# Outer products of two token tiles summed apart, over 64 rows each in turn and into different PSUM banks, with the weights placed by one product and fewer marks

## The chip, the cores and the metric

The kernel runs on one core of one Trainium2 chip. The metric is the device time of one execution in microseconds, as the median of several runs. The profile is of one more execution, and its times are counted from the start of its span.

## What is computed

A decoder block on x (32 x 56 tokens, 128 channels): self attention with rotary positions, cross attention over 1500 context rows per batch entry, and an expert layer with product keys. Only the last is touched. It takes 1792 tokens and reads, cut to what matters:

```python
q = (xn @ w_q.T).reshape(b, s, 2, NH, KD).transpose(2, 0, 1, 3, 4)
sim = jnp.einsum('pbnhd,hkpd->pbnhk', q, keys_p)          # two sets of 32 keys, 8 heads
scores, idx = jax.lax.top_k(sim, K)                       # best 8 of each set
all_scores = (scores[0][..., :, None] + scores[1][..., None, :]).reshape(b, s, NH, K * K)
sc, pk = jax.lax.top_k(all_scores, K)                     # best 8 pairs per head
indices = jnp.take_along_axis(all_idx, pk, axis=-1)
wd = down[indices]
hmid = jnp.einsum('bnd,bnhkd->bnhk', inputs, wd)
hmid = jax.nn.sigmoid(sc) * jax.nn.gelu(hmid, approximate=False)
wu = up[indices]
return jnp.einsum('bnhk,bnhkd->bnd', hmid, wu)
```

So each token picks 8 experts in each of 8 heads, 64 in all, out of 1024, and each pick has a weight.

## The kernel before, in words

The expert layer comes last. It works on seven "duos", each of two tiles of 128 tokens (t = 0 and 1). For a tile the 64 picks of a token are 64 rows, so the 128 partitions hold both tiles: rows 0 to 63 are the picks of tile 0, rows 64 to 127 those of tile 1. An expert number is split in u (128 values) and v (8 values). All experts' hidden values are computed densely (`hidden`, ScalarE's `gelus`), and the picks turn into a dense matrix of weights per token: `spread` sums, for token n of both tiles, an outer product of "which u" (`pick_u`, 128 columns, the stationary operand) with "which v, times the weight" (`placed`, the moving operand). The weight is kept as two half-precision parts, so each token takes two matmuls (`b_hi`, `b_lo`) that accumulate. Since both tiles share the 128 rows, `placed` has 16 columns, 8 for each tile, with zeros where a row belongs to the other tile. A duo is 128 tokens x 2 parts = 256 matmuls into banks 0 to 3, 32 tokens a bank.

The engines' programs are written by hand, with counting semaphores, and each engine runs its own in order:

- VectorE, `duo(i)`: `best_keys(i + 1, 0)` (top 8 of both key sets, candidates, top 8 of these), `parts(i)` (waits for `ew_copied`), `mark(i + 1, 0)`, `picks(i)` (makes `pick_v`, `eu8`, `placed` and 14 of the 16 slices of `pick_u`, and at its end counts `picks`), then `best_keys(i + 1, 1)` and `mark(i + 1, 1)`. `mark` compares the winning positions with the numbers 0 to 19 of the 20 candidates (`hit`).
- GpSimd: `numbers` and `experts` (multiplies `hit` by the candidates' expert numbers `cexp`), and `mix` (weights times hidden values).
- TensorE, `duo(i)`: `weight_transpose(i)`, key scores, `expert_transposes(i)` (20 matmuls that sum and turn `hit`), `hidden(i + 1)`, `gather(i - 1)`, key scores, `spread(i)`, which waits for `picks`.
- ScalarE: copies `expert_transposes`' result (`ew_copied`), the hidden values, two slices of `pick_u`, the sigmoid of the weights, and the four banks of `spread` into `act_w` (`mix_copies`, for the last duo VectorE does this with the product by the hidden values).

So `spread(i)` starts when VectorE ends `picks(i)`, and VectorE meets its result again only in `parts(i + 1)`, by way of `expert_transposes(i + 1)`, which stands behind `spread(i)` on TensorE. In the last duo `picks`, `spread`, the products and `gather` follow one another with nothing beside them.

Of the kernel before, what the change touches and what calls it, by code (L numbers as in the profile page):

```python
# [40 lines left out]
TILE = 128  # L41
# [6 lines left out]
SPANS = ((0, 1, 8, 0), (1, 1, 4, 8), (2, 2, 2, 12), (4, 4, 1, 16))  # L48
LN_EPS = 1e-5
# [48 lines left out]
def decoder_block(nc, x, zeros, ctx, ctx_t, pack_a, pack_b, pack_q, out):  # L98
# [3 lines left out]
    with ExitStack() as stack:  # L102
# [105 lines left out]
        placed = sb("placed", [128, 2 * V, TILE], F32)  # L208
        parts16 = placed[:, :, :].rearrange("p v n -> p (v n)").bitcast(F16).rearrange("p (v n w) -> p v n w", v=2 * V, w=2)
# [86 lines left out]
        def _(pool):  # L296
# [33 lines left out]
            ch.did(nc.gpsimd.iota(iota_c[:, :, :], pattern=[[1, NCAND], [0, HK]], base=0, channel_multiplier=0))  # L330
            ch.did(nc.gpsimd.tensor_copy(ident16[:, :], ident))
            ch.wait()
            pool.sem_inc(s["iota_done"], 1)


            def numbers(i, t):
# [7 lines left out]
                for a0, na_, nb_, at in SPANS:  # L344
# [83 lines left out]
        def _(act):  # L428
# [157 lines left out]
            def mix_copies(i, b0, b1):  # L586
                for b in range(b0, b1):
                    act.wait_ge(s["bank_spread"], 4 * i + (b + 1))
# [74 lines left out]
        def _(dve):  # L663
# [279 lines left out]
            def mark(i, t, but=0):  # L943
                ch.wait(but)
                if after(i, 1):
# [3 lines left out]
                    hit[:, :, t, :], pos[:, t].rearrange("p (o h) k -> p o (h k)", o=1).to_broadcast([128, NCAND, HK]),  # L949
                    iota_c[:, :, :], ALU.is_equal).then_inc(s["hit_ready"], 1)  # L950
# [12 lines left out]
            def picks(i):  # L963
# [26 lines left out]
            for t in range(2):  # L990
                best_keys(0, t)
                mark(0, t)
# [8 lines left out]
            for i in range(DUOS - 1):  # L1001
# [4 lines left out]
            last4 = hit[:, :, 1, :].rearrange("p c (h k) -> p c h k", h=NH)  # L1006
            nc.vector.tensor_tensor(last4, last4, cexp[:, :, 1, :].rearrange("p c (h o) -> p c h o", o=1).to_broadcast([128, NCAND, NH, TOPK]),
                                    ALU.mult).then_inc(s["expert_ready"], 1)
# [7 lines left out]
            for b in range(4):  # L1016
                dve.wait_ge(s["bank_spread"], 4 * (DUOS - 1) + b + 1)
                for t in range(2):
                    n0 = (DUOS - 1) * 2 * TILE + t * TILE + b * 32
                    last = nc.vector.scalar_tensor_tensor(  # L1020
                        act_w[:, t, :, b * 32:(b + 1) * 32], bank(b).rearrange("p (n t v) -> p t v n", t=2, v=V)[:, t], 1.0 / W_UP,
                        gelu[:, :, n0:n0 + 32], ALU.mult, ALU.mult)
# [409 lines left out]
```

## Time and profile before

| | |
|---|---|
| median of 3 runs | 441.94 us (441.4 to 442.98) |
| the profiled execution | 441.58 us, its span 439.80 us |
| self attention | about 0 to 110 us |
| cross attention | about 110 to 240 us |
| expert layer | about 245 to 440 us, a duo every 24.6 us |
| instructions of the expert layer's `spread` | 1792 matmuls, at L1331 and L1332 |

A row of a timeline begins with the start in us and the duration in us, then the engine, the line of the kernel, the operation and its operands. Where several instructions are merged ("x16"), the duration is that from the first start to the last end. "PE" is TensorE, "DVE" VectorE, "ACT" ScalarE, "POOL" GpSimd. A note in square brackets is the idle time before the row and what ended it.

### The profile page before, as it was taken

The numbers are of one execution on the slowest core, as the hardware profiler recorded it, in microseconds if no ns is written. First come the engines' busy times: TensorE is split into PE (matmuls) and PEld (weight loads), VectorE is DVE, ScalarE is ACT, GpSimd is POOL, SyncE is SP. The second block draws the span as 40 slices with busy tenths as digits, with TensorE's granted clock in tenths as the row PEclk, the third lists the DMA queues.
The fourth block names the chain that finished last, engine by engine and source line by source line (L and its number), as shares of the span: only waits on it lengthen the run. The fifth ranks groups of instructions, "written<-read, shape, count | busy, mean of one in ns | idle before, by whom it ended". The sixth has DMA issues, their size and how long they took to land. (4 is left out here: it accounts for less than half of the span.)

```text
span 439.8 us, 12970 instructions
## 1 busy us (share of the span) xinstructions
PE 387.4 (88%) x4861; PEld 294.7 (67%) x4861; DVE 340.7 (77%) x1645; ACT 201.0 (46%) x376; POOL 106.7 (24%) x157
## 2 busy tenths in 40 slices
PE   7999999989899999999998677596969779695967
PEld 3577777766556757676778346575858678685867
DVE  3999999994635535353557599999999999999981
ACT  1465555574734435343465444455362725344220
POOL 1222222210300000000000051471817365462400
PEclk9999999998999999999999576669695957667676
DMA  8991000020599999999400000000000000000000
GB/s 237 426 419 80 0 0 0 1 97 1 223 429 427 410 357 410 423 422 416 167 3 1 0 1 2 3 1 14 4 12 4 13 0 1 13 3 12 4 15 12
DMA packets 9058, 55.66 MB, mean 127 GB/s; under 512 B 804, under 2 KB 4388, under 8 KB 4644
## 3 DMA queue, kind: packets, MB, share of 16 engines
q1 hardware_dynamic: 8868, 54.46, 31.0%
q8 instruction: 28, 0.46, 0.4%
q10 hardware_dynamic: 144, 0.59, 0.4%
q14 instruction: 18, 0.15, 0.1%
HBM read 54.14 MB, written 0.92 MB: 125 GB/s over the span
## 5 line engine op out<-in xcount | busy, mean ns | idle before, releaser
L1331 PE MATMUL PS<-placed,AR 128*128 128x16 f16 x896 | 54.4, 192 | 29.9 <-DVE AR L983 29.9
L1331 PEld LDWEIGHTS PS<-placed,AR 128*128 128x128 f16 x896 | 53.6, 108 | 34.4 <-issue 19.5
L763 DVE TENSOR_REDUCE max<-PS 128x1 f32<-128x1500 f32 x16 | 27.5, 1720 | 42.9 <-PE PS L1194 42.9
L1332 PE MATMUL PS<-placed,AR 128*128 128x16 f16 x896 | 54.3, 192 | 0.0
L1332 PEld LDWEIGHTS PS<-placed,AR 128*128 128x128 f16 x896 | 53.7, 107 | 0.0
L341 POOL TENSOR_SCALAR idf<-idx 128x64 f32<-128x64 uint16 x14 | 3.4, 243 | 198.6 <-DVEq L935 136.4
L1217 PE MATMUL PS<-AR 125*64 125x128 f32 x768 | 45.6, 275 | 0.0
L1217 PEld LDWEIGHTS PS<-AR 125*64 125x64 f32 x768 | 41.5, 137 | 2.9 <-issue 0.9
L908 DVE FIND_INDEX8 idx<-val,PS 128x8 uint16<-128x32 f32 x224 | 37.6, 184 | 0.0
L589 ACT ACTIVATE x<-PS 128x512 f32<-128x512 f32 x24 | 14.3, 597 | 47.5 <-PE PS L1332 47.5
L983 DVE TENSOR_SCALAR AR<-eu 128x1024 f16<-128x1024 uint16 (+1 forms) x112 | 34.5, 384 | 0.2
L361 POOL TENSOR_TENSOR xn<-xn,cexp 128x1280 f16<-128x1280 f16 x13 | 31.1, 2392 | 11.8 <-DVE cand L919 6.8
L518 ACT ACTIVATE AR<-PS 125x512 f32<-125x512 f32 x32 | 17.3, 594 | 34.5 <-PE PS L1203 34.5
L1297 PE MATMUL PS<-XT,KB 128*128 (+1 forms) x112 | 30.5, 433 | 0.0
L1347 PE MATMUL PS<-KB,x 128*128 128x128 f32 x224 | 29.6, 289 | 0.0
L1194 PE MATMUL PS<-AR,XA 128*64 128x500 f32 x120 | 29.0, 592 | 0.0
L1347 PEld LDWEIGHTS PS<-KB,x 128*128 128x128 f32 x224 | 28.5, 206 | 0.3 <-DVE x L1020 0.3
L1297 PEld LDWEIGHTS PS<-XT,KB 128*128 128x128 f32 x112 | 24.7, 226 | 4.8 <-issue 1.0
L371 POOL TENSOR_TENSOR x<-x,AR 128x1024 f32<-128x1024 f32 x11 | 25.9, 2375 | 5.2 <-DVE cand L919 3.3
L912 DVE MAX8 val<-PS 128x8 f32<-128x32 f32 x224 | 23.2, 176 | 4.6 <-PE PS L1304 4.6
L524 ACT ACTIVATE AR<-PS,nb 128x1500 f32<-128x1500 f32 x16 | 24.2, 1511 | 4.2 <-DVE nb L765 4.0
L1304 PE MATMUL PS<-Wsim,xbn 128*128 128x512 f32 x28 | 21.7, 876 | 4.7 <-DVEq L934 3.4
(146 smaller groups left out, 822.6 us busy)
## 6 DMA issues: line engine op xcount, KB each, us to landing
AR<-ctx SPq DMA_DIRECT2D x16, 1536.0 KB, 8.6
AR<-ctx_t SPq DMA_DIRECT2D x10, 1500.0 KB, 9.1
XT<-ctx_t SPq DMA_DIRECT2D x6, 1500.0 KB, 10.0
KB<-pack_b SPq DMA_DIRECT2D x1, 1280.0 KB, 28.5
XA<-pack_q SPq DMA_DIRECT2D x1, 1024.0 KB, 4.9
out<-res SPq DMA_DIRECT2D x6, 128.0 KB, 1.8
KA<-pack_a ACTq DMA_DIRECT2D x1, 578.0 KB, 4.9
XA<-x SPq DMA_DIRECT2D x2, 224.0 KB
```

The lines of the kernel that those rows point to most:

```text
L361: nc.gpsimd.tensor_tensor(h4, h4, cexp[:, :, t, :].rearrange("p c (h o) -> p c h o", o=1).to_broadcast([128, NCAND, NH, TOPK]), ALU.mult). ...
L371: nc.gpsimd.tensor_tensor(act_w[:, t], act_w[:, t], gelu[:, :, bass.ds(i * 2 * TILE + t * TILE, TILE)], ALU.mult).then_inc(s["mixed"], 1)
L524: nc.scalar.activation(prob2[par].rearrange("p (g m) -> p g m", g=NG), PS[:, 0:NG, 0:TG * ROWS], ACT.Exp, bias=nb2[:, 0:1], scale=0.25, ac ...
L763: ch.did(nc.vector.tensor_reduce(max2[:, :], PS[:, 0:NG, 0:TG * ROWS], AX.XY, ALU.max))
L908: ch.did(nc.vector.max_index(i_t[:, a, h, :], v_t[:, a, h, :], sim[:, a, h, :]))
L983: last = nc.vector.tensor_single_scalar(pick_u[:, n, a * V:(a + 1) * V], eu8[:, n, :], a * V, op=ALU.is_equal)
L1194: last = mm(PS[b * TP:(b + 1) * TP, g, 0:TG * ROWS], q2T[:, p * 128 + b * TP:p * 128 + (b + 1) * TP], ctxT[n][:, b, g, :], **one)
L1217: last = mm(bank(O_BANK, 0, 128)[b * TP:(b + 1) * TP, :], prob2T[0:ROWS, t, b * TP:(b + 1) * TP], ring[slot][0:ROWS, b, t, :], start=t == ...
L1297: last = mm(bank(r, k * 256, k * 256 + 256), wb("down")[:, v * U:(v + 1) * U], xlT[:, bass.ds(i * 2 * TILE, 2 * TILE)], **one)
L1331: mm(o, pick_u[:, n, :], b_hi[:, :, n], start=True, stop=False)
L1332: last = mm(o, pick_u[:, n, :], b_lo[:, :, n], start=False, stop=True)
L1347: last = mm(o, act_w[:, t, v, :], wb("up")[:, v * C:(v + 1) * C], start=False, stop=v == V - 1)
```

## The change

Three things are done. `spread` takes each token's two tiles by two matmuls of 64 rows each with 8 moving columns, tile 0 from partitions 0 to 63 and tile 1 from 64 to 127, in turn, into different banks (tile t, tokens in halves of 64: bank 2t + half). `placed` then needs no zeros and no second set of columns, and one product over 128 partitions makes it. And the marks are made and multiplied in two pieces: 12 candidates that any of the 8 winners can be, and 8 candidates that only the winners 4 to 7 can be; the other places are zeroed once. The candidates of `cexp` and `iota_c` are put in an order that suits this. The copies out of the four banks follow the new layout.

```diff
@@ the sums of outer products (TensorE, spread)
-                    o = bank(n // 32, (n % 32) * 16, (n % 32) * 16 + 16)
-                    mm(o, pick_u[:, n, :], b_hi[:, :, n], start=True, stop=False)
-                    last = mm(o, pick_u[:, n, :], b_lo[:, :, n], start=False, stop=True)
-                    if n % 32 == 31:
-                        last.then_inc(s["bank_spread"], 1)
+                    at = (n % 64) * V
+                    for part, start in ((b_hi, True), (b_lo, False)):
+                        for t in range(2):
+                            r = slice(t * HK, (t + 1) * HK)
+                            last = mm(bank(2 * t + n // 64, at, at + V), pick_u[r, n, :], part[r, :, n], start=start, stop=not start)
+                            if n % 64 == 63 and not start:
+                                last.then_inc(s["bank_spread"], 1)
@@ weights placed (VectorE, picks)
-        placed = sb("placed", [128, 2 * V, TILE], F32)
+        placed = sb("placed", [128, V, TILE], F32)
-                for t in range(2):
-                    r = slice(t * HK, (t + 1) * HK)
-                    ch.did(nc.vector.tensor_tensor(placed[r, t * V:(t + 1) * V, :], pick_v[r, :, :],
-                                                   both[r, :].rearrange("p (o n) -> p o n", o=1).to_broadcast([HK, V, TILE]), ALU.mult))
+                ch.did(nc.vector.tensor_tensor(placed[:, :, :], pick_v[:, :, :],
+                                               both.rearrange("p (o n) -> p o n", o=1).to_broadcast([128, V, TILE]), ALU.mult))
@@ marks (VectorE, mark)
-                    hit[:, :, t, :], pos[:, t].rearrange("p (o h) k -> p o (h k)", o=1).to_broadcast([128, NCAND, HK]),
-                    iota_c[:, :, :], ALU.is_equal).then_inc(s["hit_ready"], 1)
+                    hit[:, 0:FULL, t, :], pos[:, t].rearrange("p (o h) k -> p o (h k)", o=1).to_broadcast([128, FULL, HK]),
+                    iota_c[:, 0:FULL, :], ALU.is_equal)
+                nc.vector.tensor_tensor(
+                    hit[:, FULL:NCAND, t, :].rearrange("p c (h k) -> p c h k", h=NH)[:, :, :, LATE:TOPK],
...
@@ experts (GpSimd; the last one on VectorE in the same two pieces)
-                h4 = hit[:, :, t, :].rearrange("p c (h k) -> p c h k", h=NH)
-                nc.gpsimd.tensor_tensor(h4, h4, cexp[:, :, t, :].rearrange("p c (h o) -> p c h o", o=1).to_broadcast([128, NCAND, NH, TOPK]),
-                                        ALU.mult).then_inc(s["expert_ready"], 1)
+                for c0, c1, k0 in ((0, FULL, 0), (FULL, NCAND, LATE)):
+                    h4 = hit[:, c0:c1, t, :].rearrange("p c (h k) -> p c h k", h=NH)[:, :, :, k0:TOPK]
...
@@ set-up on GpSimd
-            ch.did(nc.gpsimd.memset(placed[:, :, :], 0.0))
+            for c0, c1, first in MARKED:
+                ch.did(nc.gpsimd.iota(iota_c[:, c0:c1, :], pattern=[[1, c1 - c0], [0, HK]], base=first, channel_multiplier=0))
+            pool.wait_ge(s["t_copied"], 12)
+            nc.gpsimd.memset(hit[:, FULL:NCAND, :, :], 0.0).then_inc(s["iota_done"], 1)
@@ copies out of the four banks (ScalarE, mix_copies and weights_between)
-                    last = nc.scalar.activation(act_w[:, :, :, b * 32:(b + 1) * 32].rearrange("p t v n -> p (t v) n"),
-                                                bank(b).rearrange("p (n w) -> p w n", w=2 * V), ACT.Copy, scale=1.0 / W_UP)
+                    last = nc.scalar.activation(act_w[:, t, :, half * 64:(half + 1) * 64],
+                                                bank(2 * t + half).rearrange("p (n v) -> p v n", v=V), ACT.Copy, scale=1.0 / W_UP)
-                mix_copies(i, 0, 3)
+                mix_copies(i, 0, 2)
                 weights(i + 1, 1)
-                mix_copies(i, 3, 4)
+                mix_copies(i, 2, 4)
@@ the last duo's banks (VectorE)
-                for t in range(2):
-                        act_w[:, t, :, b * 32:(b + 1) * 32], bank(b).rearrange("p (n t v) -> p t v n", t=2, v=V)[:, t], 1.0 / W_UP,
+                    act_w[:, t, :, half * 64:(half + 1) * 64], bank(2 * t + half).rearrange("p (n v) -> p v n", v=V), 1.0 / W_UP,
```

On VectorE in the sixth duo, `parts(5)` to the 14 slices of `pick_u`, before:

```order
L955 SCALAR_TENSOR_TENSOR halves<-PS,halves 128x128
L956 TENSOR_SCALAR ev<-eT 128x128
L957 TENSOR_SCALAR eu<-eT 128x256
L948 TENSOR_TENSOR xn<-pos,iota_c 128x20x64
L968 TENSOR_TENSOR pick_v<-ev,iota_v 128x1024
L970 TENSOR_TENSOR eu<-eu,iota_u 128x512
L976 TENSOR_TENSOR placed<-pick_v,halves 64x1024 x2
L983 TENSOR_SCALAR AR<-eu 128x128x8 x14
```

and now:

```order
L972 SCALAR_TENSOR_TENSOR halves<-PS,halves 128x128
L973 TENSOR_SCALAR ev<-eT 128x128
L974 TENSOR_SCALAR eu<-eT 128x256
L961 TENSOR_TENSOR xn<-pos,iota_c 128x12x64
L964 TENSOR_TENSOR xn<-pos,iota_c 128x8x8x4
L985 TENSOR_TENSOR pick_v<-ev,iota_v 128x1024
L987 TENSOR_TENSOR eu<-eu,iota_u 128x512
L991 TENSOR_TENSOR placed<-pick_v,halves 128x1024
L998 TENSOR_SCALAR AR<-eu 128x128x8 x14
```

The two products over 64 partitions that make `placed` are one over 128, and each mark is two instructions, of 768 and 256 elements per partition, for one of 1280.

On TensorE in the last duo, from its `weight_transpose` on; before, the outer products come as pairs of rows like the last two here, 128 times:

```order
L1310 MATMUL PS<-KA,weight 128x128
L1316 MATMUL PS<-ident,xn 128x128 x20
L1341 MATMUL PS<-KA,x2s 128x128
L1347 MATMUL PS<-KB,x 128x128 x8
L1341 MATMUL PS<-KA,x2s 128x128
L1347 MATMUL PS<-KB,x 128x128 x8
L1331 MATMUL PS<-placed,AR 128x16
L1332 MATMUL PS<-placed,AR 128x16
```

and now:

```order
L1329 MATMUL PS<-KA,weight 128x128
L1335 MATMUL PS<-ident,xn 128x128 x20
L1362 MATMUL PS<-KA,x2s 128x128
L1368 MATMUL PS<-KB,x 128x128 x8
L1362 MATMUL PS<-KA,x2s 128x128
L1368 MATMUL PS<-KB,x 128x128 x8
L1353 MATMUL PS<-placed,AR 128x8 x512
```

Nothing else moves on TensorE: 256 matmuls of 16 columns became 512 of 8 columns, at the same place, each over half of the rows.

On ScalarE at the end of the sixth duo, where the copies out of the banks (`x<-PS`) and the second tile's weights stand, before:

```order
L611 ACTIVATE x2s<-XT 128x128 x2
L584 ACT_TABLE_LOAD
L584 ACTIVATE weight<-best 128x64
L589 ACTIVATE x<-PS 128x16x32 x3
L584 ACTIVATE weight<-best 128x64
L589 ACTIVATE x<-PS 128x16x32
L623 ACTIVATE eT<-PS 128x256
```

and now:

```order
L624 ACTIVATE x2s<-XT 128x128 x2
L596 ACT_TABLE_LOAD
L596 ACTIVATE weight<-best 128x64
L602 ACTIVATE x<-PS 128x8x64 x2
L596 ACTIVATE weight<-best 128x64
L602 ACTIVATE x<-PS 128x8x64 x2
L636 ACTIVATE eT<-PS 128x256
```

The weights of the second tile are made after two copies and not after three, and two copies are left for the end of `spread` and not one.

## Rows read from the trace of the kernel before

**Rows 1.** The page's head: span, then busy time, share and instructions of each engine.

```profile
span 439.8 us, 12970 instructions
...
PE 387.4 (88%) x4861; PEld 294.7 (67%) x4861; DVE 340.7 (77%) x1645; ACT 201.0 (46%) x376; POOL 106.7 (24%) x157
```

**Rows 2.** Busy time by stretch; columns are named in the first row.

```profile
core 0: us, PE busy (x) PEld busy (x) DVE busy (x) ACT busy (x) POOL busy (x), PEclk, DMA share, GB/s
...
304.90:329.52 24.62, 20.24 (x333) 17.43 (x334) 24.52 (x177) 11.65 (x21) 12.71 (x16) 0.79 0.03 8
...
422.86:430.48 7.62, 7.62 (x256) 7.62 (x256) 4.95 (x20) 0.00 (x0) 0.00 (x0) 0.50 0.02 4
```

**Rows 3.** VectorE's waits from 250 to 440 us.

```profile
DVE x L1020 <- PE PS L1332: 3.0, 3, 1.2
```

**Rows 4.** Timeline of VectorE, third duo's parts, mark and picks.

```profile
319.18 0.28 DVE L955 SCALAR_TENSOR_TENSOR halves<-PS,halves 128x128 f16<-128x128 f32 x1
319.37 0.74 DVE L956 TENSOR_SCALAR ev<-eT 128x128 uint16<-128x128 uint16 x1
...
320.17 0.81 DVE L948 TENSOR_TENSOR xn<-pos,iota_c 128x1280 f16<-128x1280 uint16 x1
320.91 0.68 DVE L968 TENSOR_TENSOR pick_v<-ev,iota_v 128x1024 f16<-128x1024 uint16 x1
321.51 0.68 DVE L970 TENSOR_TENSOR eu<-eu,iota_u 128x512 uint32<-128x512 uint32 x1
322.11 2.46 DVE L976 TENSOR_TENSOR placed<-pick_v,halves 64x1024 f32<-64x1024 f16 x2
324.61 4.78 DVE L983 TENSOR_SCALAR AR<-eu 128x1024 f16<-128x1024 uint16 x14
```

**Rows 5.** Matmuls of L1331 alone by stretch; the fourth number is the granted clock.

```profile
304.90:306.10 1.20, 1.20 (x20) 1.20 (x21) 1.00 0.00 0
306.30:312.40 6.10, 6.10 (x106) 6.10 (x105) 0.50 0.02 5
```

**Rows 6.** Timeline of TensorE behind the second duo's outer products.

```profile
312.50 0.19 PE L1332 MATMUL PS<-placed,AR 128*128 128x16 f16 x1
312.53 0.45 PE L1310 MATMUL PS<-KA,weight 128*128 128x128 f32 x1
...
314.77 2.06 PE L1316 MATMUL PS<-ident,xn 128*128 128x128 f16 x20
```

**Rows 7.** Timeline of ScalarE, same place.

```profile
312.73 0.60 ACT L589 ACTIVATE x<-PS 128x512 f32<-128x512 f32 x1 [1.17 <-PE PS L1332]
...
317.15 0.31 ACT L624 ACTIVATE halves<-PS 128x128 f16<-128x128 f32 x1
```

**Rows 8.** Timeline of GpSimd, same place.

```profile
312.32 2.39 POOL L361 TENSOR_TENSOR xn<-xn,cexp 128x1280 f16<-128x1280 f16 x1 [0.83 <-DVE xn L948]
315.37 4.67 POOL L371 TENSOR_TENSOR x<-x,AR 128x1024 f32<-128x1024 f32 x2 [0.65 <-DVE cand L919]
```

**Rows 9.** Timeline of TensorE in the self attention, small matmuls.

```profile
60.06 1.04 PE L1095 MATMUL PS<-KA,AR 128*128 128x128 f32 x8
...
61.35 1.14 PE L1107 MATMUL PS<-AR 128*64 128x18 f32 x32
...
63.56 0.61 PE L1082 MATMUL PS<-AR 32*64 32x224 f32 x8
```

**Rows 10.** Timeline of the last duo, VectorE and TensorE.

```profile
410.79 1.49 DVE L1007 TENSOR_TENSOR xn<-xn,cexp 128x1280 f16<-128x1280 f16 x1
412.20 3.37 DVE L1011 TENSOR_TENSOR x<-x,AR 128x1024 f32<-128x1024 f32 x1
...
430.78 0.76 DVE L1020 SCALAR_TENSOR_TENSOR x<-PS,AR 128x256 f32<-128x256 f32 x2 [1.23 <-PE PS L1332]
...
431.26 3.78 PE L1347 MATMUL PS<-KB,x 128*128 128x128 f32 x16
...
435.26 2.26 PE L1347 MATMUL PS<-KB,x 128*128 128x128 f32 x16
```

More of the change, by code:

```diff
@@ L48 @@
 SPANS = ((0, 1, 8, 0), (1, 1, 4, 8), (2, 2, 2, 12), (4, 4, 1, 16))
+MARKED = ((0, 4, 0), (4, 12, 8), (12, 16, 4), (16, 20, 16))
+FULL, LATE = 12, TOPK // 2
 LN_EPS = 1e-5
@@ L207, in decoder_block @@
         pick_v = sb("pick_v", [128, V, TILE], F16)
[L208 to L209 removed]
+        placed = sb("placed", [128, V, TILE], F32)
+        parts16 = placed[:, :, :].rearrange("p v n -> p (v n)").bitcast(F16).rearrange("p (v n w) -> p v n w", v=V, w=2)
         b_lo, b_hi = parts16[:, :, :, 0], parts16[:, :, :, 1]
@@ L343, in numbers @@
                 ch.wait()
-                for a0, na_, nb_, at in SPANS:
+                ch.did(nc.gpsimd.tensor_tensor(
+                    cexp[:, :, t, :].rearrange("p (a b) h -> p a b h", b=4)[:, 0:4:3],
+                    idf[:, t, 0, :, 0:1].rearrange("p h (a o) -> p a o h", o=1).to_broadcast([128, 2, 4, NH]),
+                    idf[:, t, 1, :, :].rearrange("p h (a b) -> p a b h", a=2), ALU.add))
+                for a0, na_, nb_, at in ((1, 1, 4, 4), (2, 2, 2, 8), (4, 4, 1, 16)):
                     ch.did(nc.gpsimd.tensor_tensor(
@@ L359, in experts @@
                 pool.wait_ge(s["hit_ready"], 2 * i + (t + 1))
-                h4 = hit[:, :, t, :].rearrange("p c (h k) -> p c h k", h=NH)
-                nc.gpsimd.tensor_tensor(h4, h4, cexp[:, :, t, :].rearrange("p c (h o) -> p c h o", o=1).to_broadcast([128, NCAND, NH, TOPK]),
-                                        ALU.mult).then_inc(s["expert_ready"], 1)
+                for c0, c1, k0 in ((0, FULL, 0), (FULL, NCAND, LATE)):
+                    h4 = hit[:, c0:c1, t, :].rearrange("p c (h k) -> p c h k", h=NH)[:, :, :, k0:TOPK]
+                    last = nc.gpsimd.tensor_tensor(h4, h4, cexp[:, c0:c1, t, :].rearrange("p c (h o) -> p c h o", o=1).to_broadcast([128, c1 - c0, NH, TOPK - k0]),
+                                                   ALU.mult)
+                last.then_inc(s["expert_ready"], 1)
             def mix(i, gated, tiles=2):
@@ L991, in _ @@
                 best_keys(0, t)
+                if t == 0:
+                    dve.wait_ge(s["iota_done"], 2)
                 mark(0, t)
@@ L1005, in _ @@
             dve.sem_inc(s["apart"], 1)
-            last4 = hit[:, :, 1, :].rearrange("p c (h k) -> p c h k", h=NH)
-            nc.vector.tensor_tensor(last4, last4, cexp[:, :, 1, :].rearrange("p c (h o) -> p c h o", o=1).to_broadcast([128, NCAND, NH, TOPK]),
-                                    ALU.mult).then_inc(s["expert_ready"], 1)
+            for c0, c1, k0 in ((0, FULL, 0), (FULL, NCAND, LATE)):
+                h4 = hit[:, c0:c1, 1, :].rearrange("p c (h k) -> p c h k", h=NH)[:, :, :, k0:TOPK]
+                last = nc.vector.tensor_tensor(h4, h4, cexp[:, c0:c1, 1, :].rearrange("p c (h o) -> p c h o", o=1).to_broadcast([128, c1 - c0, NH, TOPK - k0]),
+                                               ALU.mult)
+            last.then_inc(s["expert_ready"], 1)
             dve.wait_ge(s["mix_copied"], 2 * (DUOS - 1))
@@ L1017, in _ @@
                 dve.wait_ge(s["bank_spread"], 4 * (DUOS - 1) + b + 1)
-                for t in range(2):
-                    n0 = (DUOS - 1) * 2 * TILE + t * TILE + b * 32
-                    last = nc.vector.scalar_tensor_tensor(
-                        act_w[:, t, :, b * 32:(b + 1) * 32], bank(b).rearrange("p (n t v) -> p t v n", t=2, v=V)[:, t], 1.0 / W_UP,
-                        gelu[:, :, n0:n0 + 32], ALU.mult, ALU.mult)
-                    last.then_inc(s["last_mixed" if b == 3 else "dve"], 1)
-                    ch.n += b < 3
-                if b == 2:
+                t, half = b % 2, b // 2
+                n0 = (DUOS - 1) * 2 * TILE + t * TILE + half * 64
+                last = nc.vector.scalar_tensor_tensor(
+                    act_w[:, t, :, half * 64:(half + 1) * 64], bank(2 * t + half).rearrange("p (n v) -> p v n", v=V), 1.0 / W_UP,
+                    gelu[:, :, n0:n0 + 64], ALU.mult, ALU.mult)
+                last.then_inc(s["last_mixed" if half else "dve"], 1)
+                ch.n += 1 - half
+                if b == 1:
                     ch.wait()
```

4 lines of the change are left out of this document (3 added, 1 removed).

## The prediction

> **What bounds the kernel now.** I read the page's head first: TensorE is busy for most of the span, but its weight loads overlap its matmuls, so this says little [rows 1]. The stretches say more. In the expert layer a duo takes 24.62 us, and VectorE is busy for 24.52 of them, TensorE for 20.24 [rows 2]. The waits say the same from the other side: between 250 and 440 us VectorE waits for another engine 3 times, 3.0 us in all, all in the last duo [rows 3]. So VectorE sets the pace of the first six duos, and an instruction taken from it there is gained in full, as long as nothing that it waits for gets later. What comes back to it from `spread` is `ew_copied`: the outer products end at 312.7, `expert_transposes` start at 314.77 behind a key score [rows 6], ScalarE's second copy ends at 317.15 + 0.31 = 317.46 [rows 7], and VectorE starts `parts` at 319.18 [rows 4]. The slack is 1.72 us. In the last duo there is none: `spread` runs alone from 422.86 to 430.48 [rows 2], and products and `gather` follow [rows 10].
>
> **The placing.** The two products of L976 start at 322.11 and the next instruction at 324.61 [rows 4]: 2.50 us, 1.25 us each. VectorE's time goes by elements per partition (1024 each here), and one product over 128 partitions has as many as one over 64; that the partitions cost nothing I take from L968, which handles 1024 elements over 128 partitions in 0.60 us and so shows no surcharge [rows 4]. Saved: 1.25 us in each of seven duos, on VectorE's path in all of them.
>
> **The marks.** L948 takes 0.74 us from start to start for 1280 elements and L968, between the same types, 0.60 for 1024 [rows 4]: 0.55 ns per element and 0.04 fixed. The piece of 768 costs 0.46. The piece of 256 goes in runs of 4 elements, which no row shows. If it keeps the pace it costs 0.18, and a mark gains 0.10; if it goes at the pace of the placing (1.25 us for 1024, 1.2 ns each) it costs 0.34, and a mark loses 0.06. Over 14 marks that is -1.4 to +0.8 us; I take 0 and keep both ends. The last duo's product of L1007 has a fifth fewer elements: 0.3 of its 1.49 us [rows 10], which I don't count, since `mix_copied`, for which VectorE waits right behind it, gets later (below).
>
> **GpSimd.** Its product over 1280 elements takes 2.39 us [rows 8]; 1024 in two pieces are some 2.0. It ends 0.4 us sooner, and TensorE, which starts `expert_transposes` 0.06 us behind its end at 314.71 [rows 6, 8], comes from its key score at that moment anyway: nothing. `mix` (L371) waits for a count of VectorE [rows 8] and keeps its place to it; so does L956, which ends at 320.11 just as `mix` does at 320.04 and takes 0.74 us there [rows 4, 8]. The set-up instructions run while GpSimd is otherwise idle (24% busy overall [rows 1]); VectorE's new wait for the zeroing stands behind the first `best_keys`, and is over by then. Without that cover it would cost that one instruction, once.
>
> **ScalarE's copies.** One copy takes 0.60 us, and one follows the end of `spread` [rows 7]. Now two do, so `mix_copied` comes 0.5 us later, at 313.9 in this duo; `mix` starts at 315.37 and doesn't see it [rows 8]. In the sixth duo VectorE's L1011 stands right behind it: 0 to 0.4 us, I take 0.2. In the last duo VectorE makes the copies itself: two products of 256 elements take 0.76 us and `gather` starts behind the first [rows 10]. The first now has 512 elements, and from 0.34 us each, start to start, with the fixed 0.04 to 0.07, it gets 0.27 us longer: +0.3.
>
> **The outer products.** This is the term that decides. 256 matmuls take 7.62 us, 29.8 ns each [rows 2]. At the clock's level of 2.4 GHz (granted 1.00) 20 of L1331, so 40 in all, start in 1.20 us: 30 ns; at 1.2 GHz (0.50) 212 take 6.1 us: 29 ns [rows 5]. So the pace is not that of the array's columns, neither moving nor stationary; something of fixed time stands between one load and the next matmul. There are now 512 of them. If the two row halves run this fixed step side by side, a pair takes what one matmul took and `spread` stays at 7.6 us, perhaps 8.5. If not, it takes 15.2. The trace of before has no matmul over 64 rows in turn. Its nearest rows are the self attention's [rows 9]: L1082 works on 32 rows by 64 columns, alternating row groups and column groups, and its 8 records of 224 moving columns take 0.61 us, where 8 of 128 columns over the full array (L1095) take 1.04. Less time for 1.75 times the columns can only be several tiles at once, loads included. L1107 (two column groups in turn, 18 columns) takes 1.14 us for 32, 36 ns each, with so few columns that they can't be what it waits for. The first row speaks for side by side, the second shows that no row of small matmuls has gone below 29 ns each. I take side by side, since the change alternates row groups and banks just as L1082 does. The lengthening that is hidden: up to 1.7 us a duo, by the slack; past that VectorE waits in each of six duos, and in the last duo every microsecond counts from the first.
>
> **The sum**, against the profiled execution's 441.58 us (439.80 of span and 1.8 around it): six duos -7.5, last duo -1.25 + 0.3 + 0.2 = -0.75, marks 0, `spread` 0 in the six and 0 to +0.9 in the last, 0.3 taken. Together -8.0: 433.6. The median of the runs is 0.36 above the profiled one, so **434.0**.
>
> **Rival 1: each matmul keeps its 29.8 ns** (no overlap, slower than before). `spread` gets 7.6 us longer. Of this 5.9 reach VectorE in each of six duos (7.6 less the slack of 1.7), and 7.6 in the last: +43.0, less 8.3 saved: 476. For it: outer products at two clocks and L1107, another kind of matmul, meet at 29 to 36 ns each [rows 5, 9], as a limit on handing out instructions would have it. Against: L1082 [rows 9]. A milder form, 20 to 29 ns per matmul, decides where the gain ends: six times (g - 1.7) plus g equals 8.3 at g = 2.65 us, so at 10.3 us or 20 ns per matmul. Below that the kernel gets faster, above slower. The Trainium skill has a rule that speaks for this rival: TensorEngine Tiling (Array Packing), section Instruction Overhead, says that each matmul costs some 60 cycles however few columns it has, and advises against taking a tiling factor from a dimension that is already small; TensorE: Matmul & The Clock Gate, section Back-to-back issue gap, puts that floor at about 25 ns. By it 512 matmuls would take 12.8 us, and the kernel, as an estimate from the page, some 460. The trace agrees in that no row of small matmuls goes below 29 ns each; whether that holds for tiles in turn no run here shows.
>
> **Rival 2: halves overlap in part.** The step of L1107, 36 to 37 ns [rows 9], may be what a pair takes. Then `spread` lasts 9.5 us: +0.2 in six duos, +1.9 in the last: 437, still faster.
>
> **Rival 3: the freed time goes elsewhere**, and the time stays within 0.3%: another chain would have to be as long as VectorE's. TensorE's has 1.7 us of slack and shortens with the placing too, GpSimd's `mix` follows VectorE. I see none; little chance.
>
> **The clock in the last duo.** `gather` of the first tile takes 3.78 us for 16 at the lower level, that of the second 2.26 [rows 10]. Where the level changes can move by either: up to 1.5 us both ways, for the range.
>
> **How the numbers follow.** Side by side 0.56 (434.0; its own range 431 to 437), in part up to 10.3 us 0.12 (436 to 441), 20 to 27 ns per matmul 0.14 (442 to 464), the full 29.8 ns 0.14 (476), no change by another chain 0.04. So 0.66 faster, 0.05 the same, 0.29 slower; 0.3% (1.3 us) is about what a measurement of this kernel can tell from no change. The range runs from 431.0, with the marks' best end and a favourable clock, to 461, and leaves out the full rival 1 and little else.
>
> **What the profile after would show.** Right: one placing row of 1.2 us a duo over 128 partitions, `spread`'s 512 matmuls in 7.6 to 9 us, a duo in 23.4 us with VectorE busy throughout. Wrong: VectorE waiting at `parts` for `ew_copied`, with ScalarE's copy behind a later `expert_transposes`, and `spread` over 10 us. The marks' second piece should read 0.2 to 0.35 us. What would make me wrong first of all is the pace of 64-row matmuls in turn, of which the trace of before has no sample.

## The result, and the profile after

The changed kernel takes **461.44 us** (median of 4 runs, 458.5 to 463.47) against 441.74 us before (4 runs beside it, 441.4 to 442.98): a ratio of 1.045, with a 95% interval of 1.038 to 1.052. It is 19.7 us slower. The profiled execution took 460.31 us, its span 458.3. Some executions of these kernels are slower than the others of the same kernel; the medians and ranges here are of all runs, the ratios and their intervals of the fast ones alone.

The page's head, where [rows 1] showed before. VectorE is busy for 11 us less (340.7 before), and its share of the span has fallen:

```profile
span 458.3 us, 16575 instructions
...
PE 382.4 (83%) x6653; PEld 289.7 (63%) x6653; DVE 329.5 (72%) x1649; ACT 199.0 (43%) x376; POOL 102.8 (22%) x173
...
L1353 PE MATMUL PS<-placed,AR 64*128 64x8 f16 x3584 | 52.5, 172 | 49.1 <-issue 35.0
```

The last row is the group of all outer products: 3584 of them, and TensorE stood idle 49.1 us ahead of them, 35.0 of it "issue", which is time in which it waited for nothing that the profile shows.

Busy time by stretch (columns as in [rows 2]): the second duo, the third, and the last `spread` alone.

```profile
302.75:329.62 26.87, 19.56 (x589) 16.82 (x590) 23.87 (x178) 12.70 (x23) 12.08 (x18) 0.75 0.05 13
329.62:360.38 30.76, 20.90 (x590) 17.89 (x591) 22.39 (x178) 9.41 (x19) 12.10 (x18) 0.67 0.02 4
436.30:448.35 12.05, 7.31 (x512) 7.05 (x512) 3.87 (x15) 0.78 (x3) 0.00 (x0) 0.70 0.06 15
```

A duo took 24.62 us with VectorE busy for 24.52 [rows 2]. It now takes 26.87 with 23.87, and one of them takes 30.76. The last `spread` took 7.62 and takes 12.05, of which TensorE is busy only 7.31.

TensorE in the second duo's `spread`, where a row's bracket is the idle time before it:

```profile
302.75 2.10 PE L1353 MATMUL PS<-placed,AR 64*128 64x8 f16 x146 [0.70 <-DVE AR L998]
...
306.27 1.88 PE L1353 MATMUL PS<-placed,AR 64*128 64x8 f16 x128 [1.42 <-issue]
...
310.00 1.88 PE L1353 MATMUL PS<-placed,AR 64*128 64x8 f16 x128 [1.85 <-issue]
...
313.73 1.64 PE L1353 MATMUL PS<-placed,AR 64*128 64x8 f16 x110 [1.85 <-issue]
```

This is the view that tells it. Within a piece 128 matmuls take 1.7 us from first start to last start (1.88 with the last one's own time): **13.4 ns each, or 26.7 ns for a pair of tiles**, where one matmul took 29.8 [rows 2]. So the row halves do run side by side. But after 146, 274 and 402 matmuls the engine stops for 1.4 to 1.85 us, and the pieces start 3.73 us apart. 128 matmuls with their weight loads are 256 instructions. The queue that brings TensorE's instructions has these transfers of 16,384 bytes (so 64 bytes an instruction) in the same stretch, start and duration in us:

```
303.85 1.08
307.39 1.14
311.11 1.31
314.85 1.39
```

The periods agree: each fetch starts 1.1 us after the stream resumed (307.39 and 306.27, 311.11 and 310.00), lasts 1.1 to 1.4 us, and the next 128 matmuls start 1.3 to 1.5 us behind its end (310.00 and 308.53). A piece comes 3.7 us after the last here (3.4 to 4.0 in the other spreads) and is used up in 1.7. Before, a piece lasted 128 x 29.8 ns = 3.8 us: long enough. All seven spreads after have three gaps each, 1.3 to 2.3 us from one matmul's start to the next, always 128 matmuls apart, which makes them 12.05 to 12.55 us long from first to last start; with the gaps taken out they would be 6.8.

The page's row of that queue (transfers, MB, share), before and after:

```profile
q8 instruction: 28, 0.46, 0.4%
```

```profile
q8 instruction: 49, 0.80, 0.8%
```

Waits from 250 us to the end, for other engines and for "issue": in all, times, longest.

```profile
PE PS L1353 <- issue: 35.0, 21, 2.1
...
POOL x L383 <- ACT x L602: 30.0, 6, 7.0
...
DVE halves L972 <- ACT halves L637: 22.1, 6, 8.3
...
DVE x L1039 <- PE PS L1353: 8.5, 2, 5.9
...
DVE x L1030 <- ACT x L602: 4.8, 1, 4.8
```

VectorE, which waited for no one before the last duo [rows 3], now waits at `parts` in all six: this is the wait that the prediction named as the sign of its being wrong. In the last duo most of the wait comes earlier, at L1030 for ScalarE's copies (4.8 us, the last row). The longest of the six, 8.3 us, belongs to the duo of 30.76 us. In it TensorE's loop jumps back to its start, and the engine is short of instructions once more there (the queue's transfers of this moment start at 342.25 and 342.96, and the second ends at 344.99):

```profile
346.90 0.45 PE L1329 MATMUL PS<-KA,weight 128*128 128x128 f32 x1 [4.66 <-issue]
```

TensorE's program runs the second to the fifth duo as a loop of two passes of two duos; the first duo and the last two are written out. A duo has 589 matmuls and 590 loads now, 333 and 334 before, so by 64 bytes an instruction the loop's body grew from about 85 to about 151 KB. Before, the queue started a piece at 335.68 and the next at 395.16 us: the second pass ran out of what was there. After, it brought the whole body again.

VectorE in the third duo's `parts`, `mark` and `picks`, where [rows 4] showed before:

```profile
319.70 0.31 DVE L972 SCALAR_TENSOR_TENSOR halves<-PS,halves 128x128 f16<-128x128 f32 x1 [2.97 <-ACT halves L637]
319.91 1.73 DVE L973 TENSOR_SCALAR ev<-eT 128x128 uint16<-128x128 uint16 x1
321.56 0.21 DVE L974 TENSOR_SCALAR eu<-eT 128x256 uint16<-128x256 uint16 x1
321.70 0.54 DVE L961 TENSOR_TENSOR xn<-pos,iota_c 128x768 f16<-128x768 uint16 x1
322.17 0.28 DVE L964 TENSOR_TENSOR xn<-pos,iota_c 128x256 f16<-128x256 uint16 x1
322.37 0.68 DVE L985 TENSOR_TENSOR pick_v<-ev,iota_v 128x1024 f16<-128x1024 uint16 x1
322.97 0.68 DVE L987 TENSOR_TENSOR eu<-eu,iota_u 128x512 uint32<-128x512 uint32 x1
323.57 1.21 DVE L991 TENSOR_TENSOR placed<-pick_v,halves 128x1024 f32<-128x1024 f16 x1
324.71 4.78 DVE L998 TENSOR_SCALAR AR<-eu 128x1024 f16<-128x1024 uint16 x14
```

ScalarE's copies and GpSimd's `mix` behind the same `spread`, where [rows 7, 8] showed before:

```profile
315.39 1.08 ACT L602 ACTIVATE x<-PS 128x512 f32<-128x512 f32 x2 [6.23 <-PE PS L1353]
```

```profile
316.90 4.66 POOL L383 TENSOR_TENSOR x<-x,AR 128x1024 f32<-128x1024 f32 x2 [4.71 <-ACT x L602]
```

The copies come at 315.39, `mix` can start only then and ends at 316.90 + 4.66 = 321.56, and VectorE's L973, which takes 0.21 us in the last duo of before, where nothing runs on GpSimd, ends 0.08 us later and takes 1.73. Before it ended with `mix` too and took 0.74 [rows 4, 8]. In both kernels it ends 0.08 to 0.09 us behind the product each time one is running, whatever it takes; in the changed kernel it takes 1.08, 1.73, 1.42, 0.97 and 1.25 us so, and 0.22 in the duo of 30.76 us, where `mix` is over.

**The account of a duo** (26.87 less 24.62 = +2.25 us): the wait at `parts` +2.97, L973 +0.99 (1.73 less 0.74), the placing -1.36 (L991 to L998 is 1.14 us for 2.50), two marks -0.07 each (0.47 + 0.20 for 0.74), and -0.28 at the candidates (0.82 us for 1.09; the experiment with the marks alone shows these): sum +2.2. This is the second duo alone; L973 costs less in most others, 2.7 us in all six. Over the whole the distances of the spreads' starts show +2.2, +2.25, +6.1, +2.0, +2.0, +3.2, then +4.4 for the last `spread` and +0.6 behind it: 22.8 us. The first `spread` started 4.3 us earlier than before (275.76 for 280.08). The first duo's placing and marks should be 1.5 of it; the rest lies where the executions differ anyway (275.8 to 282.3 over the kernels of this document). 18.5 is left in the span.

### The profile page after: what moved, and what is told of

The parts are those of the page before. It is cut to its first block and busy times, and to the rows that moved or that the text cites. A ratio compares the mean times of both kernels' runs of the same rounds, so it can differ in the third digit from the quotient of the medians.

```text
span 458.3 us, 16575 instructions
## 1 busy us (share of the span) xinstructions
PE 382.4 (83%) x6653; PEld 289.7 (63%) x6653; DVE 329.5 (72%) x1649; ACT 199.0 (43%) x376; POOL 102.8 (22%) x173
## 3 DMA queue, kind: packets, MB, share of 16 engines
q1 hardware_dynamic: 8868, 54.46, 29.8%
## 5 line engine op out<-in xcount | busy, mean ns | idle before, releaser
L1353 PE MATMUL PS<-placed,AR 64*128 64x8 f16 x3584 | 52.5, 172 | 49.1 <-issue 35.0
L1353 PEld LDWEIGHTS PS<-placed,AR 64*128 64x128 f16 x3584 | 49.9, 98 | 55.4 <-issue 45.0
L602 ACT ACTIVATE x<-PS 128x512 f32<-128x512 f32 x24 | 13.0, 595 | 66.6 <-PE PS L1353 66.6
L998 DVE TENSOR_SCALAR AR<-eu 128x1024 f16<-128x1024 uint16 (+1 forms) x112 | 34.4, 384 | 0.0
L1368 PE MATMUL PS<-KB,x 128*128 128x128 f32 x224 | 31.7, 302 | 1.7 <-POOL x L383 1.6
L1368 PEld LDWEIGHTS PS<-KB,x 128*128 128x128 f32 x224 | 30.2, 217 | 2.3 <-POOL x L383 1.8
L372 POOL TENSOR_TENSOR xn<-xn,cexp 128x768 f16<-128x768 f16 (+1 forms) x26 | 27.4, 1075 | 11.4 <-DVE cand L932 6.8
L339 POOL MEMSET xn<- 128x1024 f16 x1 | 1.0, 956 | 127.7 <-ACT XT L573 127.7
L1316 PE MATMUL PS<-XT,KB 128*128 (+1 forms) x112 | 29.2, 419 | 0.0
L1222 PE MATMUL PS<-KA,AR 128*125 128x128 f32 x192 | 23.8, 274 | 0.4 <-ACT AR L536 0.4
L319 POOL TENSOR_TENSOR AR<-AR 128x128 f32<-128x128 f32 x16 | 7.9, 492 | 71.1 <-DVE AR L737 71.1
```

What stands on the lines that cost most here:

```text
L372: last = nc.gpsimd.tensor_tensor(h4, h4, cexp[:, c0:c1, t, :].rearrange("p c (h o) -> p c h o", o=1).to_broadcast([128, c1 - c0, NH, TOPK ...
L998: last = nc.vector.tensor_single_scalar(pick_u[:, n, a * V:(a + 1) * V], eu8[:, n, :], a * V, op=ALU.is_equal)
L1222: last = nc.tensor.transpose(bank(P_BANKS[g], k * 128, k * 128 + 128)[0:ROWS, :], prob2[p % 2][:, t * ROWS:(t + 1) * ROWS], ident)
L1316: last = mm(bank(r, k * 256, k * 256 + 256), wb("down")[:, v * U:(v + 1) * U], xlT[:, bass.ds(i * 2 * TILE, 2 * TILE)], **one)
L1353: last = mm(bank(2 * t + n // 64, at, at + V), pick_u[r, n, :], part[r, :, n], start=start, stop=not start)
L1368: last = mm(o, act_w[:, t, v, :], wb("up")[:, v * C:(v + 1) * C], start=False, stop=v == V - 1)
```

## The experiments

The theory (A) after this result: the row halves overlap, and what is too slow is the supply of TensorE's instructions, in pieces of 256; where the instructions are there already, `spread` takes 6.8 us. The rival (B): the 64-row matmuls in turn stall by themselves, by banks, accumulation or the operands' read. The kernel before was run beside them: 441.6 us (437.09 to 446.32, 23 runs) for the first four, 441.76 (437.55 to 446.08, 17 runs) for the next four, 439.27 (one run) for the last two.

**One duo as the loop's body.** The code of one duo is four times run instead of two duos twice. No matmul, wait or operand is changed.

```diff
-            with pe.Fori(0, (DUOS - 3) // 2) as i:
-                for j in range(2):
-                    duo(2 * i + (1 + j))
+            with pe.Fori(1, DUOS - 2) as i:
+                duo(i)
```

> The changed kernel, TensorE's hardware loop with one duo in its body, run four times, instead of two duos run twice; nothing else. Theory A (instruction supply): spread's gaps stand exactly 128 matmuls apart, which is 256 instructions or one 16 KB piece of the instruction queue; TensorE drains a piece in 1.7 us and a new one comes only every 3.7 us. A loop body that stays in the engine's buffer is not fetched again (the two-duo body of the kernel before, five pieces, was fetched in its first pass only). One changed duo is about five pieces as well. So the spreads of the passes 2 to 4 should have no gap and last 6.8 us, the other four 12.1 to 12.5 as now, and the kernel about 446 us. Theory B (the gaps are made by the matmuls themselves, by their banks, addresses or semaphores): nothing changes, seven spreads of 12.1 to 12.5 us and 459 to 463 us.

Measured: 447.71 us (445.09 to 450.47), ratio 1.016 (1.010 to 1.022), where 446 was expected. The second duo's `spread`, the loop's first pass, and the third's, its second pass:

```profile
305.69 2.10 PE L1353 MATMUL PS<-placed,AR 64*128 64x8 f16 x146 [2.07 <-DVE AR L998]
...
309.09 1.88 PE L1353 MATMUL PS<-placed,AR 64*128 64x8 f16 x128 [1.31 <-issue]
...
312.55 1.88 PE L1353 MATMUL PS<-placed,AR 64*128 64x8 f16 x128 [1.58 <-issue]
...
316.55 1.64 PE L1353 MATMUL PS<-placed,AR 64*128 64x8 f16 x110 [2.12 <-issue]
...
332.43 6.98 PE L1353 MATMUL PS<-placed,AR 64*128 64x8 f16 x512 [1.63 <-DVE AR L998]
```

The same 512 matmuls, from the same lines, have three gaps in the first pass and none in the second, third and fourth (6.81, 6.82, 6.81 us). The instruction queue starts no transfer between 317.7 and 388.6 us, the time of these three passes. Theory B can't say that. A steady duo takes 22.83 us.

**The kernel before with the same loop**, as a control.

```diff
-            with pe.Fori(0, (DUOS - 3) // 2) as i:
-                for j in range(2):
-                    duo(2 * i + (1 + j))
+            with pe.Fori(1, DUOS - 2) as i:
+                duo(i)
```

> Control: the kernel before with the same edit of the loop. Theory A: its spread drains a piece in 3.8 us and has no gaps, so there is nothing to gain: 441 to 442.5 us. Theory B: the same.

Measured: 439.73 us (437.88 to 442.9), a little under the expected 441, ratio 0.999 (0.995 to 1.003); all spreads 7.64 us without a gap. The loop's form does nothing where pieces last 3.8 us.

**The marks alone**, in the kernel before: two pieces and GpSimd's two products, with the old outer products, placing and copies.

```diff
-                    hit[:, :, t, :], pos[:, t].rearrange("p (o h) k -> p o (h k)", o=1).to_broadcast([128, NCAND, HK]),
-                    iota_c[:, :, :], ALU.is_equal).then_inc(s["hit_ready"], 1)
+                    hit[:, 0:FULL, t, :], pos[:, t].rearrange("p (o h) k -> p o (h k)", o=1).to_broadcast([128, FULL, HK]),
+                    iota_c[:, 0:FULL, :], ALU.is_equal)
...
```

> The kernel before with the marks' part of the change alone (two pieces for a mark and for its product, candidates in the new order, one more set-up step); outer products, placing and copies as before. The changed kernel's rows give 0.47 + 0.20 us for a mark against 0.74: 0.07 less, 14 times, on VectorE, which is busy throughout. Theory A and B: 1.0 us faster, 440.7, barely to be told from no change. A rival, that GpSimd's split product delays the expert transposes: 442 or more.

Measured: 439.13 us (435.95 to 442.87), ratio 0.994 (0.990 to 0.997), and 24.22 us a duo: -0.40, or 2.8 us in seven duos, more than the 1.0 expected. The marks' own time is 0.14 of it. The rest stands beside GpSimd's product. VectorE's four candidate sums, first in the kernel before, then here, and GpSimd's product here:

```profile
314.01 1.09 DVE L919 TENSOR_TENSOR cand<-val 128x64 f32<-128x64 f32 x4
```

```profile
315.02 0.81 DVE L932 TENSOR_TENSOR cand<-val 128x64 f32<-128x64 f32 x4
```

```profile
313.34 2.11 POOL L373 TENSOR_TENSOR xn<-xn,cexp 128x768 f16<-128x768 f16 x2 [0.77 <-DVE xn L964]
```

Before, GpSimd's product ended at 312.32 + 2.39 = 314.71 [rows 8], 0.7 us into the candidate sums; here it ends at 315.45, 0.43 into them. That they lose 0.28 us less, as much as the product is shorter (2.39 less 2.11), fits with their waiting for its end; no run changed this alone.

**The high part only.** The matmuls of `b_lo` are left out, 256 remain, and the result lacks the weights' low part.

```diff
-                    for part, start in ((b_hi, True), (b_lo, False)):
+                    for part, start in ((b_hi, True),):
```

> The changed kernel without the matmuls of the weights' low half-precision part: 256 matmuls over 64 rows in turn per spread instead of 512 (the result loses the low part). Theory A: two pieces of instructions instead of four, so 3.4 us of matmuls and one gap or two of 1.3 to 2.3 us: a spread of 5 to 7 us, inside VectorE's slack, and 430 to 434 us in all. Theory B with gaps by count of matmuls gives one gap too; by banks or semaphores it keeps all three gaps of now, 3.4 + 5.6 = 9 us and some 437 us.

Measured: 427.38 us in one run, below the expected 430 to 434, with spreads of 4.9 to 5.4 us where a gap stands. The second duo's `spread` and, with one bracket less, the fourth's (the second pass of the two-duo loop):

```profile
299.61 2.09 PE L1353 MATMUL PS<-placed,AR 64*128 64x8 f16 x146 [0.73 <-DVE AR L998]
303.40 1.64 PE L1353 MATMUL PS<-placed,AR 64*128 64x8 f16 x110 [1.70 <-issue]
...
345.21 3.56 PE L1353 MATMUL PS<-placed,AR 64*128 64x8 f16 x256 [1.33 <-DVE AR L998]
```

With half the matmuls the body of two duos is about 85 KB again, and its second pass (the fourth and the fifth duo) has no gap: 3.4 us for 256. The first, second, third and sixth have one of "issue"; the last one's stop, 0.97 us at half of the tokens, ends with VectorE's L998, the second half of `pick_u`. So what counts is the bytes of the body, not how many duos it holds.

**The order within a token.** Both parts of tile 0, then both of tile 1, with the one-duo loop.

```diff
-                    for part, start in ((b_hi, True), (b_lo, False)):
-                        for t in range(2):
+                    for t in range(2):
+                        for part, start in ((b_hi, True), (b_lo, False)):
```

> The changed kernel with TensorE's one-duo loop, and each token's four matmuls in another order: both parts of tile 0, then both of tile 1, so that two neighbours of each pair work on the same 64 rows. Instructions, banks and operands are the same. Read in the spreads of the loop's passes 2 to 4, where no gap stands. Theory A with overlap of row halves: the overlap needs neighbours on different rows; half of the neighbours now share them, and the pace falls from 13.3 ns per matmul to between 20 and 30 ns, a spread of 10 to 15 us and a kernel of 465 to 480 us. Rival: TensorE hands out a matmul every 13.3 ns whatever the rows: 6.8 us as in the order of the change, 447 us.

Measured: 450.03 us in one run, and in the passes whose code is there:

```profile
335.47 6.99 PE L1353 MATMUL PS<-placed,AR 64*128 64x8 f16 x512 [1.96 <-DVE AR L998]
```

This expectation missed: I had thought that two neighbours on the same rows would cost 20 to 30 ns each. It is 13.4 ns as before, which taken alone would speak for the rival. Two of a half may stand next to each other without loss; only the tile-by-tile order below shows what it costs when 128 do.

**The loop over the duos 2 to 6**, so that only the first and the last are written out; it computes one surplus key score.

```diff
-            with pe.Fori(0, (DUOS - 3) // 2) as i:
-                for j in range(2):
-                    duo(2 * i + (1 + j))
-            duo(DUOS - 2)
+            with pe.Fori(1, DUOS - 1) as i:
+                duo(i)
             duo(DUOS - 1)
```

> The changed kernel with the one-duo loop run over duos 2 to 6 (one surplus key score in duo 6 makes its code the same). Theory A: the spread of duo 6 loses its three gaps too, 5.4 us less, of which VectorE's wait for the copies (4.8 us) comes back: 442 to 444 us against the 447.7 of the loop over four duos. Rival, the gaps of the last duos have another cause: 447 to 448.

Measured: 441.58 us (438.13 to 446.28), just under the expected 442 to 444, ratio 0.999 (0.994 to 1.004). Three of seven spreads have gaps, the last one among them with 12.46 us, and there every microsecond counts.

**The loop over the duos 2 to 7**, where a branch skips what the last duo hasn't got.

```diff
-            duo(DUOS - 2)
-            duo(DUOS - 1)
+            def looped(i):
...
+                with pe.If(i < DUOS - 1):
+                    hidden(i + 1)
...
+                with pe.If(i < DUOS - 2):
+                    key_scores(i + 2, 0)
+                spread(i)
+            with pe.Fori(1, DUOS) as i:
+                looped(i)
```

> The same with the last duo in the loop as well, its missing parts skipped by branches inside the body, so only duo 1 stands apart and duo 2 is the loop's first pass. Theory A: the last spread is alone on the path and its 5.3 us of gaps come off in full: 437 to 439 us, 0.5 to 1% faster than the kernel before. Rival: branches inside the body cost a refetch each, 1.5 to 2 us at up to three places per pass, and nothing is gained over the loop to duo six.

The semaphore counts are adapted to the loop: `picks` counts by two, ScalarE adds one step to `h_done`, and `gather` in the loop waits for both tiles' `mix` at once. Measured: 434.54 us (433.56 to 437.72), ratio 0.987 (0.981 to 0.993), faster than the expected 437 to 439. The last `spread` now takes 6.79 us, 5.67 less than in the run before; the first `spread` also started 1.7 us earlier in this profile, at the place where executions differ anyway. A steady duo takes 22.8 us, as with the one-duo loop, so the changed waits cost and save nothing there.

**All seven duos in the loop.**

```diff
+            def looped(i):
+                weight_transpose(i)
...
+                with pe.If(i > 0):
+                    pe.wait_ge(s["x2s_ready"], i)
...
+                    gather(i - 1, False)
...
+            with pe.Fori(0, DUOS) as i:
+                looped(i)
```

> The same with all seven duos in TensorE's loop. Theory A: only the first pass has gaps; duo 2's spread loses 5.5 us of them, of which about 3.5 reached VectorE: 433 to 436 us, 1.3 to 2% faster than the kernel before. This is near the sum of the prediction, which had no gaps. Rival, as in the run before: 440 or more.

Here `hidden`'s wait for the copies moves into the loop's body as well. Measured: **432.79 us** (431.5 to 436.47), ratio 0.984 (0.977 to 0.991): faster than both kernels, and just under what was expected. The fetch of the last piece starts at 291.93 us. The page's queue row, the busy time of a duo, and the first and the last `spread`:

```profile
q8 instruction: 20, 0.33, 0.3%
```

```profile
306.24:329.08 22.84, 19.53 (x590) 16.48 (x590) 22.80 (x178) 12.35 (x23) 12.15 (x19) 0.85 0.02 7
```

```profile
278.83 2.65 PE L1351 MATMUL PS<-placed,AR 64*128 64x8 f16 x186 [5.75 <-DVE AR L1000]
283.31 1.88 PE L1351 MATMUL PS<-placed,AR 64*128 64x8 f16 x128 [1.83 <-issue]
287.04 1.88 PE L1351 MATMUL PS<-placed,AR 64*128 64x8 f16 x128 [1.85 <-issue]
290.78 1.11 PE L1351 MATMUL PS<-placed,AR 64*128 64x8 f16 x70 [1.85 <-issue]
...
415.50 6.97 PE L1351 MATMUL PS<-placed,AR 64*128 64x8 f16 x512 [0.34 <-DVE AR L1000]
```

VectorE is busy for 22.80 of 22.84 us again, and the time is near what the prediction's sum said for the changed kernel (434.0). That is partly luck, since terms that the sum hadn't got cancel: a steady duo takes 22.84 us and not 23.4 (placing -1.36, marks -0.14, candidate sums -0.28 against 24.62), and the last `spread` is 0.8 us shorter than before and not equal, but the first duo, whose `spread` still has its gaps, takes 27.41. The forms of the loop, with TensorE's "issue" waits within `spread`:

| kernel | gaps | their time | median |
|---|---|---|---|
| the changed kernel | 21 | 35.0 us | 461.44 us |
| one duo as body | 12 | 19.8 us | 447.71 us |
| duos 2 to 6 | 9 | 14.9 us | 441.58 us |
| duos 2 to 7 | 6 | 9.9 us | 434.54 us |
| all seven | 3 | 5.5 us | 432.79 us |

**Tile by tile.** With all seven duos in the loop, each half takes its 128 matmuls of tile 0, then its 128 of tile 1. Same instructions, no alternating of rows.

```diff
-                for n in range(TILE):
...
-                    for part, start in ((b_hi, True), (b_lo, False)):
-                        for t in range(2):
+                for h in range(2):
...
+                    for t in range(2):
...
+                        for n in range(64 * h, 64 * h + 64):
...
+                            for part, start in ((b_hi, True), (b_lo, False)):
```

> The kernel with all duos in TensorE's loop, the 512 matmuls of a spread in another order: in each half the 128 matmuls of tile 0, then the 128 of tile 1, so the row halves never lie near one another. Same instructions, no gaps from the second pass on. Theory of overlap (a matmul takes 27 to 30 ns on its rows and two halves run side by side): without a partner on the other rows the pace falls to 27 to 30 ns, a spread to 13.7 to 15.2 us and the kernel to 465 to 480. Rival (13.3 ns is what any such matmul takes, for it has 8 columns and 64 rows): 6.8 us and 432 to 435.

Measured: 464.92 us in one run, at the lower edge of the expected range.

```profile
335.02 13.55 PE L1352 MATMUL PS<-placed,AR 64*128 64x8 f16 x512 [0.82 <-DVE AR L1000]
```

26.2 ns each: without row halves to alternate with, a 64-row matmul takes as long as a pair took. And at that pace, where a piece lasts 3.35 us, the first pass, whose code is fetched, has only one short gap left (0.68 us).

**All rows.** The same number of matmuls over all 128 rows, with 8 columns; each tile's sums then hold both tiles' picks.

```diff
-                            last = mm(bank(2 * t + n // 64, at, at + V), pick_u[r, n, :], part[r, :, n], start=start, stop=not start)
+                            last = mm(bank(2 * t + n // 64, at, at + V), pick_u[:, n, :], part[:, :, n], start=start, stop=not start)
```

> The kernel with all duos in TensorE's loop, each of the 512 matmuls over all 128 rows instead of 64 (both tiles' picks then go into both tiles' sums, so the result is not the block's). Columns, banks and order as in the change. Theory of overlap: no halves to run side by side, 27 to 30 ns each, a spread of 13.7 to 15.2 us and 465 to 480 in all. Rival (the 8 columns alone make 13.3 ns): 6.8 us and 432 to 435.

Measured: 465.12 us in one run.

```profile
332.12 13.80 PE L1351 MATMUL PS<-placed,AR 128*128 128x8 f16 x512 [1.36 <-DVE AR L1000]
```

26.7 ns each, no gaps in any pass, though the first one's code is fetched here too: its four transfers start at 277.63, 281.09, 284.64 and 288.37 us, 3.5 to 3.7 apart, and a piece lasts 3.4. So the 3.7 us of the changed kernel is no fixed pace of the queue. The banks change here from matmul to matmul as in the change, so it isn't the banks that make 13.4 ns possible but the rows. These two runs are what the prediction's rival 1 would have looked like: side by side is real, and worth 6.6 us a `spread`.

## Why the prediction was wrong, by its steps

- **What bounds the kernel**: right for before. After, the wait at `parts` that had 1.72 us of slack decides in six duos. The slack was read right within 0.2 us: `spread` got 4.8 us longer (12.45 for 7.62), and 2.97 of it arrived in the second duo, which leaves 1.9 covered.
- **The placing**: right. 1.36 us saved a duo where 1.25 was forecast.
- **The marks**: within their bounds: -0.07 each; the second piece takes 0.20 us start to start, the low end of 0.18 to 0.34.
- **GpSimd: nothing**: wrong by 0.28 us a duo, 2 us in all, in the good direction. I asked only who waits for GpSimd's result, not what VectorE does while GpSimd works.
- **ScalarE's copies**: that `mix` doesn't see them missed. The copies came so late (315.39 for 312.73) that `mix` waited for them each time, and VectorE's L973 ended with it each time, up to 1.0 us longer than before (2.7 us over six duos). Ahead of the last duo's `parts` VectorE waited 4.8 us at L1030 for the copies, where 0.2 was taken; this too is `spread`'s lengthening. The +0.3 of its own copies was small beside that.
- **The outer products: the step that failed.** "A pair takes what one matmul took" is right: 26.7 ns for 29.8. (That the pace has nothing to do with the columns isn't quite sure: over all rows 8 columns take 26.7 where 16 took 29.8, but the order of the banks differs too.) That "`spread` stays at 7.6 us, perhaps 8.5" isn't: it takes 12.05 to 12.55 in this program. The step asked what pace the array can keep and not whether the instructions come at that pace. What it put at nothing without a reason is the supply of instructions: three stops in each of seven spreads, which made them 4.4 to 4.9 us longer. The rows to ask were there: 256 instructions in 3.8 us, 28 pieces in the queue's row, and a loop whose body grows by three quarters. Rival 1 (29.8 ns each) and its milder form (20 to 27 ns per matmul, 442 to 464 us) named a pace of the matmuls (by the prediction's own rule 27 ns gives 467, not 464); the spread's average, 12.4 us by 512 = 24 ns, falls into the latter's span, and the time too, but that is luck, for the mechanism is another: bursts at 13.4 ns with stops between them. The 36 to 37 ns a pair of rival 2 didn't show.
- **The sum**: by the prediction's own rule (six times the lengthening less the slack, plus once) a lengthening of 4.8 us gives six times 3.1 plus 4.8 = 23.4, less 8.3 saved: 15 us slower. Measured 19.7. The jump back of the loop (30.76 for 26.87, once 3.9 us) and L973 (2.7 in all) are what it lacked; the shorter candidate sums (2 us) and the marks (1 us) go against them. That makes some 19; the first `spread`'s earlier start is in part chance, so the sum can't be closed to better than 2 to 3 us.
- **The clock in the last duo** (up to 1.5 us) decided nothing: `gather` takes 3.79 and 2.64 us for 3.78 and 2.26.

The Trainium skill's page TensorEngine Tiling (Array Packing), section Instruction Overhead, which the prediction weighed, has some 60 cycles for each matmul however small, and TensorE: Matmul & The Clock Gate, section Back-to-back issue gap, some 25 ns. The runs agree for long rows of matmuls on the same rows (26.2 and 26.7 ns) and not for row halves in turn (13.4). The Trainium skill's page Runtime: NRT & Kernel Launch, section Instruction fetch mechanics, says that instructions come in blocks of 16 KiB, that 128 KiB of them fit for TensorE, and that crossing a block is mostly hidden. Size and room agree with the runs (gaps 256 instructions apart; a body of 85 KB stays, one of 151 doesn't); hidden it was at 26.7 and 29.8 ns a matmul, and not at 13.4.

What stays open: why a fetch starts only about 1.1 us after the stream has resumed, so that within a `spread` one piece and no more is on its way. No run here set out to change that; in the all-rows run, where TensorE never stops, a fetch starts 0.3 to 0.8 us after a piece is begun, if the pieces end where they do in the run with all seven duos (after 186, 314 and 442 matmuls). How large a loop's body may be between 85 and 151 KB wasn't tried either.

## What to carry to other kernels

Before splitting matmuls into more and smaller ones, count the instructions per microsecond and not only the columns: in straight code TensorE got 256 instructions (128 matmuls with their loads) every 3.4 to 4.0 us here when it stood waiting for them. A stretch of 512 matmuls at 26.7 ns ran without a stop, one at 26.2 ns had one short stop, and at 13.4 ns it starves, however well the array overlaps it; longer stretches and paces in between weren't tried. Code that runs from a loop whose body isn't fetched again (here up to about 85 KB) showed no such limit, so a change of this kind wants its loop made to fit: the same change lost 4.5% in one form of the loop and won 1.6% in another. And when an engine has "issue" waits at even distances in its instructions, look at the queue that brings its instructions before you look at its operands.

## What the runs showed of the hardware that I had not expected

- Instructions of TensorE in straight code come in pieces of 16,384 bytes, one every 3.4 to 4.0 us where TensorE waits for them; a first pass of a loop pays this, later passes do not, if the body has about 85 KB or less; at 151 KB it was fetched again, with 4.66 us of "issue" at the jump back, against 0.2 us at most with the one-duo loop, whose body was there.
- Row halves in turn: 13.4 ns per matmul with its load. Two neighbours on the same half: the same. 128 of a half in a row: 26.2. All 128 rows with 8 columns: 26.7, with 16 columns 29.8.
- A small 16-bit operation on VectorE (L973) took 0.21 us where nothing ran on GpSimd, and up to 1.77 (in the run with the other order within a token) where one of its operations was running, ending 0.08 to 0.12 us behind it each time.
